# Fused image-and-text block on one core: early expert tiles after five pairs, router columns in two matrices, opening transfers in two waves

## The chip, the cores and the metric

The kernel runs on one core of a Trainium2 chip. The metric is device time in microseconds (us) of one execution. Engines are named as in the profile: PE (TensorE, its weight loads as PEld), ACT (ScalarE), DVE (VectorE), POOL (GpSimd), SP (SyncE, which here only issues transfers).

## The reference

Sixteen sequences of 192 tokens of width 256, all fp32. The first 64 tokens of a sequence are image patches times a matrix plus a bias and a position row, the other 128 are text.

```
h = concat(patches @ W + b + pos, txt)                        # 16 x 192 x 256
x = layernorm(h)
q, k, v = x @ Wq + bq, x @ Wk + bk, x @ Wv + bv               # 16 heads of 16
scores = where(|i - j| <= half, q k / 4, -1e30)               # half from the last two rows of h and alpha
h = h + (softmax(scores) v @ W_o per head) @ Wfc + bfc
x = layernorm(h)
logits = x @ Wr + br                                          # 8 experts
gate, e = max(softmax(logits)), argmax(logits)
h = h + gate * (gelu(x @ W1[e] + b1[e]) @ W2[e] + b2[e])      # one expert per token
```

## The kernel before, in words

**Two stages.** The front works on pairs of sequences, eight pairs. A pair is three tiles of 128 rows: the text of one sequence (T0), the text of the other (T1), and the two images (TI). Tokens then go to expert tiles: 31 tiles of 128 slots, each of one expert. Each tile gathers its rows from DRAM, turns them (`turn_tokens`, L782), runs `up` (L810, two halves of 16 matmul records each), a gelu on ACT and `down` (L826, 16 records), and scatters the result to the output. `W1` of a tile (1 MB) comes from DRAM into one of four slots.

**Order in the front.** A pair has six steps j; a step k = 6P + j covers half the heads of one tile: `scores(k)` on PE into banks 0 to 3, `maxes` on DVE, `exps` on ACT, PE turns the probabilities (`turn_probs`, keys TR), DVE and ACT copy them, and two steps later `values(k)` (keys PV) multiplies them with v. Every other piece of PE work is a fill, placed by the table `FILLS` (L71) in slot A, B or C of a step: IMG the patch matrix, XT the turned normalised rows, K, Q, V, TT and ONT turns of the attention output, FC the output matrix, XF the turned rows of the second layernorm, LG the logits, RK the ranks of tokens in their experts. The third number of an entry is the shift of the pair: LG in step 5 is that of the pair before. Results go to a ring of banks 4 to 7; a fill waits until its bank's previous user, four keys back in the ring, is drained. Each engine runs the same order and waits in order.

**The router.** After FC, DVE adds the residual (`residual`, L1156) and takes mean and variance; POOL makes 1/sqrt and writes the normalised row (`normalise_new`, L1429); SP writes rows to DRAM; PE turns them (XF: 2 transposes per tile, ACT copies), multiplies them with Wr (LG: 12 matmul records per pair), and `route` (L1175) on DVE makes logits, maximum, expert. `place_tokens` (L1200) computes slots and gates two pairs later, and `enter` (L1436) on POOL writes them to a table in DRAM with three indirect transfers. `place_tokens` waits for the table writes of the pair before, since `meta` and `slot_i` exist once.

**Early tiles.** After six pairs are in the table (`EARLY_PAIRS`, L44) five tiles can be filled entirely; `COUNT`, `count_tiles`, `write_tiles` and `early_rest` on DVE in steps 1 to 3 of the last pair find them, SP reads their slots (`tile_meta`, L506) and W1, and POOL gathers four of them. Their turns and `up` begin when the attention's last step is nearly through, mixed with the last fills (`LAST`, L86, with a ring of two banks). The other 26 tiles need the whole table; `late_table` writes their experts, SP reads their slots and then the W1 of tile 5 and on.

**The opening.** SP and ACT issue all first transfers at once: w_tok 768 KB, last rows 32 KB, text 256 KB, patches 384 KB and constants 283 KB, and behind them position, biases, 640 KB of distances, the next patches, q/k/v weights 768 KB and the output weights. PE runs 14 matmuls on ones (L594) until the first patches are there.

## Time and profile before

| | |
|---|---|
| median of 3 runs | 579.27 us (578.5 to 579.87) |
| profiled execution | 578.08 us, its span 576.0 us |
| PE busy | 540.7 us (94%) |
| DVE busy | 302.8 us (53%) |
| ACT busy | 266.3 us (46%) |
| POOL busy | 197.8 us (34%) |
| granted TensorE clock over the span | 0.988 |

Busy times of an engine are shares of the span. In a timeline row the first number is the start, the second the time from there to the end of the last instruction of the group; matmuls overlap, so what a group costs is the distance to the start of the next group. A number in brackets is the idle time of the engine just before, and what ended it.

### The profile page before, as it was taken

How to read it: one execution, taken by the hardware profiler on the slowest of the kernel's cores; microseconds unless marked ns; L12 is line 12 of the kernel's file. 1: busy time of each engine (PE TensorE's matmuls, PEld its weight loads, DVE VectorE, ACT ScalarE, POOL GpSimd, SP SyncE). 2: the span in 40 equal slices, each digit the busy share in tenths (PEclk: the TensorE clock that was granted, in tenths of full speed). 3: DMA queues.
4: the chain of work that ended last, by engine and by line, in shares of the span. 5: the costliest groups of instructions: out<-in, count | busy, mean ns of one | idle time of the engine just before them, and what ended most of it. 6: DMA issues, size and time to landing. Idle time of an engine off the chain costs nothing.

```text
span 576.0 us, 16672 instructions
## 1 busy us (share of the span) xinstructions
PE 540.7 (94%) x6199; PEld 458.3 (80%) x6200; DVE 302.8 (53%) x865; ACT 266.3 (46%) x863; POOL 197.8 (34%) x240
## 2 busy tenths in 40 slices
PE   6989999999999999999999899799999999999992
PEld 3758788778787787877866798689999999999981
DVE  4667886977878869778789435211111111111110
ACT  1356574765765647646656454133333333333330
POOL 4540441631723615317124344312222222222211
PEclk8999999999999999999999999999999999999997
DMA  7290323023113222330131932495556566556200
GB/s 253 86 351 15 103 61 104 26 43 108 38 33 102 45 60 78 51 108 24 26 103 26 373 77 95 145 389 173 180 186 207 192 215 211 196 195 209 83 11 0
DMA packets 27520, 71.73 MB, mean 125 GB/s; under 512 B 9455, under 2 KB 15344, under 8 KB 22210
## 3 DMA queue, kind: packets, MB, share of 16 engines
q1 hardware_dynamic: 22146, 57.99, 31.0%
q0 software_dynamic: 4736, 11.31, 6.3%
q10 hardware_dynamic: 576, 1.58, 0.8%
q8 instruction: 43, 0.70, 0.5%
q14 instruction: 19, 0.16, 0.1%
HBM read 58.95 MB, written 10.59 MB: 121 GB/s over the span
## 4 chain that ended last, share of the span: by engine, by line
PE 74%; DVE 10%; DMA 5%; ACT 4%; issue 2%; SPq 1%; POOL 1%; DVEq 0%; POOLq 0%
PE bank L821 17%; PE bank L836 16%; PE bank L629 7%; PE bank L733 5%; PE bank L615 4%; PE bank L709 4%; PE bank L634 3%; ACT prob L924 3%; PE bank L756 3%; PE bank L655 3%; DMA slot_table<-meta,slot_i 2%; PE bank L701 2%; PE bank L738 2%; PE bank L645 2%; DMA w_sb<-in_w 2%
## 5 line engine op out<-in xcount | busy, mean ns | idle before, releaser
L924 ACT ACTIVATE prob<-bank,nmax 128x192 f32<-128x192 f32 (+1 forms) x384 | 130.3, 430 | 89.4 <-DVE nmax L1133 89.4
L1000 ACT ACTIVATE hidT<-bank,w_sb 128x128 f32<-128x128 f32 x248 | 70.6, 368 | 146.6 <-PE bank L821 146.6
L821 PEld LDWEIGHTS bank<-tokT,w_sb 128*128 128x128 f32 x992 | 115.5, 192 | 7.0 <-issue 4.9
L821 PE MATMUL bank<-tokT,w_sb 128*128 128x128 f32 x992 | 116.8, 276 | 4.4 <-DMA w_sb<-in_w 3.2
L836 PE MATMUL bank<-w_sb,hidT 128*128 x496 | 112.9, 380 | 2.3 <-DVE y_sb L1364 2.3
L836 PEld LDWEIGHTS bank<-w_sb,hidT 128*128 128x128 f32 x496 | 91.8, 190 | 14.4 <-issue 3.3
L1133 DVE TENSOR_REDUCE nmax<-bank 128x2 f32<-128x384 f32 (+1 forms) x192 | 85.1, 506 | 26.5 <-PE bank L709 21.2
L1489 POOL DMA_INDIRECT out<-y_sb,tmeta x31 | 31.1, 1004 | 138.8 <-DVE y_sb L1364 137.5
L1271 DVE COPY tokT<-bank 128x256 f32<-128x256 f32 x31 | 13.2, 425 | 90.2 <-PE bank L789 90.2
L733 PE MATMUL bank<-cst,prob 128*128 128x128 f32 x384 | 57.2, 281 | 2.6 <-ACT probT L931 1.9
L629 PE MATMUL bank<-xT,wqkv_sb 128*128 128x128 f32 x384 | 52.2, 280 | 4.0 <-DVE probT L1142 1.6
L733 PEld LDWEIGHTS bank<-cst,prob 128*128 128x128 f32 x384 | 42.5, 141 | 12.7 <-ACT probT L931 4.0
L629 PEld LDWEIGHTS bank<-xT,wqkv_sb 128*128 128x128 f32 x384 | 46.4, 192 | 7.1 <-DVE probT L1142 2.3
L1431 POOL TENSOR_SCALAR rstd<-mv 128x1 f32<-128x1 f32 x24 | 5.6, 235 | 130.5 <-DVE mv L1167 130.5
L1140 DVE COPY probT<-bank 128x384 f32<-128x384 f32 x96 | 49.5, 546 | 1.5 <-PE bank L733 1.4
L1364 DVE SCALAR_TENSOR_TENSOR y_sb<-bank,tmeta,y_sb 128x256 f32<-128x256 f32 x31 | 15.0, 485 | 60.7 <-PE bank L836 60.5
L1449 POOL DMA_INDIRECT rows_sb<-rows_scratch,tmeta x31 | 30.5, 982 | 16.3 <-issue 8.4
L1433 POOL TENSOR_SCALAR hx<-hx,mv,rstd 128x256 f32<-128x256 f32 x24 | 29.8, 1242 | 2.5
L1422 POOL TENSOR_SCALAR xhat<-h,mv,rstd 128x256 f32<-128x256 f32 x24 | 29.4, 1234 | 1.0
L615 PE MATMUL bank<-w_sb 128*128 128x256 f32 x96 | 24.9, 414 | 4.5 <-DMA w_sb<-in_patches 4.5
L1442 POOL DMA_INDIRECT slot_table<-meta,slot_i x24 | 24.2, 1010 | 12.4 <-DVE seen L1215 6.3
L615 PEld LDWEIGHTS bank<-w_sb 128*128 128x128 f32 x96 | 19.4, 208 | 7.7 <-DMA w_sb<-in_patches 5.0
(185 smaller groups left out, 724.2 us busy)
## 6 DMA issues: line engine op xcount, KB each, us to landing
w_sb<-in_w SPq DMA_DIRECT2D x31, 1028.0 KB, 4.8
w_sb<-in_w SPq DMA_DIRECT2D x8, 1024.0 KB, 5.0
rows_scratch<-hx SPq DMA_DIRECT2D x16, 256.0 KB, 2.0
w_sb<-in_patches SPq DMA_DIRECT2D x1, 2304.0 KB, 8.6
h<-in_txt SPq DMA_DIRECT2D x16, 128.0 KB
rows_scratch<-hx SPq DMA_DIRECT2D x16, 128.0 KB, 2.6
b_bc<-in_b SPq DMA_DIRECT2D x1, 1024.0 KB, 11.1
w_sb<-in_w_tok ACTq DMA_DIRECT2D x2, 384.0 KB, 4.7
```

The source lines that it names most:

```text
L615: last = mm(ps[:, 0:D], patch_sb[:, P, k, :], wtok_sb[:, k, :], start=(k == 0), stop=(k == KD - 1))
L629: last = mm(dst, wqkv_sb[:, k, c + 128 * m:c + 128 * m + 128], xT[:, k, 128 * t:128 * t + 128], start=(k == 0), stop=(k == 1))
L733: last = nc.tensor.transpose(ps[:, 128 * c:128 * c + 128], prob[:, k % 2, g, 128 * c:128 * c + 128], eye)
L821: last = mm(up_ps[r][n][:, 128 * (f % 4):128 * (f % 4) + 128], w1_sb[:, c, k * FF + 128 * f:k * FF + 128 * f + 128], tokT[:, r, k, :], sta ...
L836: last = mm(dst, hidT[:, r, k, :], w2_sb[:, bass.ds(e, 1), k, :].rearrange("p a n -> p (a n)"), start=(k == 0), stop=(k == FT - 1))
L924: last = a_(prob[:, k % 2, g, c], S[g][:, c], ACT.Exp, bias=nmax[:, g, i:i + 1])
L1000: last = a_(hidT[:, r, f, :], up_ps[r][n][:, 128 * (f % 4):128 * (f % 4) + 128], ACT.Gelu, bias=w1_sb[:, c, 2 * FF + f:2 * FF + f + 1])
L1133: v.tensor_reduce(nmax[:, g, :], S[g][:, 0:2 * n].rearrange("p (a n) -> p a n", a=2), AXX, ALU.max, negate=True).then_inc(maxed, 1)
L1140: last = v.tensor_copy(probT[:, g, :], bank_of(key)[:, 0:384])
L1433: q.tensor_scalar(hx[:, t, D:2 * D], hx[:, t, 0:D], mv2[:, t, 0:1], rstd2[:, t:t + 1], ALU.subtract, ALU.mult).then_inc(xf_ready, 1)
L1449: q.indirect_dma_start(rows_sb[:, t, :], None, rows_dram[0:EARLY_BATCHES * SEQ, :] if early else rows_dram, bass.IndirectOffsetOnAxis(ap=t ...
L1489: q.indirect_dma_start(out, bass.IndirectOffsetOnAxis(ap=tmeta[:, u, 0:1], axis=0), y_sb[:, r, :], None, bounds_check=TOK - 1, oob_is_err= ...
```

## The change

**Router.** XF and LG are gone from PE, and the copies of XF from ACT. Wr is put as 8 extra columns beside Wv (V fills are 264 wide), and Wfc times Wr as 8 extra columns beside Wfc (FC fills are 264 wide); one new fill WU of 16 matmul records in pair 0 makes the latter product and two constant rows, and POOL makes `wr_bias` for it. V's eight columns are scaled back by the standard deviation (`r_old`, DVE, 3 per pair), FC's are added (`r_raw`, DVE, 3 per pair), and POOL's new `logits` (6 small operations per pair, behind `new_rstd` of TI and ahead of its `normalise_new`) corrects for mean, bias and 1/sqrt. POOL also makes `std1`, one small operation per pair. `route` on DVE loses its first operation and its place: it ran before the drain of IMG, and now runs after it, at the end of step 5, waiting for POOL's `logits_ready`.

**Early tiles.** They are found after five pairs, in the second last pair; SP reads their slots there, and POOL gathers all five there. Two of them are turned (TK) as fills of the last pair. W1 of tiles 0 and 1 is issued after PV of step 41 is filled, that of 2 and 3 after the last Q. `up` of tile 0 moves ahead of the last turns of probabilities, and gelus of tile 0 ahead of the last copies on ACT. `meta`, `slot_i` and the table's semaphore are doubled. POOL's `enter` of the last two pairs goes ahead of the scatter of tile 0.

**Opening.** 24 matmuls on ones instead of 14. SP waits for the second text after constants, ACT after w_tok, before they issue the rest.

```diff
-EARLY_PAIRS, EARLY_TILES = 6, 5
+EARLY_PAIRS, EARLY_TILES = 5, 5
-    (0, "C"): [("ONT", T1, -1), ("XF", T0, -1), ("RK", 0, -2)],
+    (0, "C"): [("ONT", T1, -1), ("RK", 0, -2)],
-    (3, "C"): [("XF", T1, -1), ("K", T0, 1), ("XT", TI, 1)],
+    (3, "C"): [("K", T0, 1), ("XT", TI, 1)],
-    (5, "A"): [("XF", TI, -1), ("V", T0, 1)], (5, "C"): [("LG", 0, -1), ("IMG", 0, 2)],
+    (5, "A"): [("V", T0, 1)], (5, "C"): [("IMG", 0, 2)],
...
+        r += {(0, "B"): [("V", 0, TI)], (0, "C"): [("IMG", 1, 0), ("WU", 0, 0)],
+              (2, "C"): [("WF", 0, 0), ("WF", 0, 1)]}.get((j, slot), [])
-    if slot == "C" and j == 1 and P == NP - 1:
+    if slot == "C" and j == 1 and P == NP - 2:
         r.append(("COUNT", 0, 0))
+    if P == NP - 1:
+        r += {(3, "C"): [("TK", 0, 0)], (4, "B"): [("TK", 1, 0)]}.get((j, slot), [])
...
             sp.dma_start(cst[:, :], const).then_inc(const_in, 16)
+            sp.wait_ge(text_in[1], 16)
             sp.dma_start(posb_bc[:, :], pos.partition_broadcast(128)).then_inc(pos_in, 16)
...
-            for i in range(14):
+            for i in range(24):
                 mm(bank[0][:, :]..., ones_b[:, :], wide_ones, start=True, stop=True)
...
-                        last = mm(ps[:, 0:D], xT[...], wqkv_sb[:, k, 2 * D:3 * D],
+                        last = mm(ps[:, 0:DE], xT[...], wqkv_sb[:, k, 2 * D:3 * D + E],
+                if kind == "WU":
+                    pe.wait_ge(weights_in, 80)
+                    pe.wait_ge(wr_ready, 1)
...
-                        last = mm(ps[:, 0:D], onT[:, t, k, :], wf_sb[:, k, :], start=(k == 0), stop=(k == 1))
+                        last = mm(ps[:, 0:DE], onT[:, t, k, :], wf_sb[:, k, :], start=(k == 0), stop=(k == 1))
...
-            values(STEPS - 2)
+            fill(("TT", L, T1))
             pe.wait_ge(early_ready, 1)
-            turn_tokens(0, 0)
...
             up(0, 0, 0, 0)
+            values(STEPS - 2)
+            turn_probs(turns(STEPS - 1, False) + turns(STEPS - 1, True))
+            up(0, 0, 1, 0)
             values(STEPS - 1)
-            fill(("XF", L, T0))
             fill(("ONT", L, T1))
+            up(1, 1, 0, 1)
             fill(("RK", L - 1, 0))
-            up(0, 0, 1, 0)
             fill(("TT", L, TI))
             fill(("FC", L, T1))
-            up(1, 1, 0, 1)
+            up(1, 1, 1, 1)
             fill(("ONT", L, TI))
+            def last_rows():
+                fill(("FC", L, TI))
+                turn_tokens(2, 2)
+            down(0, 0, e, last_rows)
...
             act.dma_start(wtok_sb[:, lo:hi, :], w_tok[:, lo:hi, :]).then_inc(tok_in[c], 16)
-            act.dma_start(cols[:, 2:6], b_qk).then_inc(const_in, 16)
+            act.wait_ge(text_in[1], 16)
+            act.dma_start(cols[:, 2:8], b_qk).then_inc(const_in, 16)
...
-                drained_inc(last, key)
+                drained_inc(v.tensor_scalar(r_old[:, P % 2, t, :], bank_of(key)[:, D:DE], std1[:, P % 3, t:t + 1], None,
+                                            ALU.mult), key)
...
+                wait(dve, logits_ready, P)
+                v.tensor_tensor(r_raw[:, t, :], bank_of(key)[:, D:DE], r_old[:, P % 2, t, :], ALU.add)
                 last = v.tensor_tensor(hx[:, t, 0:D], bank_of(key)[:, 0:D], hb[:, P % 2, t, :], ALU.add)
...
-            def route(key):
-                await_filled(dve, key)
-                lg = v.tensor_tensor(r_lg[:, :, :], ...)
+            def route(P):
+                dve.wait_ge(logits_ready, P + 1)
                 link(v.tensor_reduce(r_mx[:, :], r_lg[:, :, :], AXX, ALU.max))
...
                 for key in fills(P, j, "C"):
                     drain(key)
+                if j == 5 and P:
+                    route(P - 1)
...
-                if P == NP - 1:
+                if P == NP - 2:
                     if j == 1:
                         await_drained(dve, ("COUNT", 0, 0))
                         count_tiles()
...
+            def logits(P):
+                pc(q.tensor_tensor(r_dm[:, :], mv2[:, :, 0], mv1[:, P % 3, :, 0], ALU.subtract))
+                pc(q.tensor_tensor(r_t[:, :, :], each(r_col), wide(r_dm[:, :]), ALU.mult))
+                pc(q.tensor_tensor(r_t[:, :, :], r_raw[:, :, :], r_t[:, :, :], ALU.subtract))
+                pc(q.tensor_tensor(r_t[:, :, :], r_t[:, :, :], each(r_bias), ALU.add))
+                pc(q.tensor_tensor(r_t[:, :, :], r_t[:, :, :], wide(rstd2[:, :]), ALU.mult))
+                wait(pool, onehot_ready, P)
+                q.tensor_tensor(r_lg[:, :, :], r_t[:, :, :], each(br_bc[:, :]), ALU.add).then_inc(logits_ready, 1)
...
+                if P == NP - 2:
+                    for t, n in ((T0, 16), (T1, 16), (TI, 32)):
+                        pool.wait_ge(rows_out[t], n * EARLY_PAIRS)
+                    for s in range(EARLY_TILES):
+                        gather(s, s, s)
...
-            normalise_new(NP - 1, TI)
-            enter(NP - 2)
-            tile(0, 0)
+            new_rstd(NP - 1, TI)
+            logits(NP - 1)
+            enter(NP - 2)
+            normalise_new(NP - 1, TI)
             enter(NP - 1)
+            scatter(0, 0, 0)
```

## Rows read from the trace of the kernel before

**Rows 1.** Windows: a steady pair, the last pair, the passage to the expert tiles.

```profile
core 0: us, PE busy (x) PEld busy (x) DVE busy (x) ACT busy (x) POOL busy (x), PEclk, DMA share, GB/s
...
211.87:250.68 38.81, 37.99 (x579) 30.29 (x580) 30.63 (x89) 23.64 (x76) 15.97 (x21) 1.00 0.27 64
...
289.00:322.70 33.70, 31.21 (x534) 23.58 (x533) 29.07 (x92) 21.98 (x71) 12.81 (x17) 1.00 0.35 119
...
322.70:379.35 56.65, 49.91 (x410) 44.90 (x409) 20.39 (x81) 20.63 (x61) 21.77 (x24) 1.00 0.53 172
```

**Rows 2.** Windows: the opening.

```profile
0.00:10.90 10.90, 5.36 (x14) 1.84 (x15) 2.82 (x14) 1.49 (x2) 3.54 (x11) 0.91 0.74 251
...
10.90:16.20 5.30, 5.28 (x14) 4.04 (x14) 3.69 (x18) 0.00 (x0) 3.59 (x4) 0.55 0.82 254
```

**Rows 3.** Timeline of PE, opening: start, us, operation, idle before.

```profile
1.03 5.36 PE L594 MATMUL bank<-ones_b 128*128 128x512 bf16 x14 [1.03 <-DVE ones_b L1035]
10.92 5.20 PE L615 MATMUL bank<-w_sb 128*128 128x256 f32 x12 [4.53 <-DMA w_sb<-in_patches]
...
17.36 3.81 PE L629 MATMUL bank<-xT,wqkv_sb 128*128 128x128 f32 x32 [0.35 <-ACT xT L954]
...
33.94 0.41 PE L620 MATMUL bank<-cst,xhat 128*128 128x128 f32 x2 [2.25 <-POOL xhat L1422]
```

**Rows 4.** Transfers issued: queue, count, KB, median us to landing.

```profile
wqkv_sb<-in_w_qkv ACTq DMA_DIRECT2D x1, 768.0 KB, 8.3
```

**Rows 5.** Timeline of PE in a steady pair.

```profile
224.98 0.55 PE L733 MATMUL bank<-cst,prob 128*128 128x128 f32 x3 [0.29 <-ACT probT L931]
...
236.28 0.38 PE L659 MATMUL bank<-cst,hx 128*128 128x128 f32 x2
236.50 1.06 PE L629 MATMUL bank<-xT,wqkv_sb 128*128 128x128 f32 x8
...
249.27 1.40 PE L665 MATMUL bank<-wr_sb,xfT 128*128 128x8 f32 x12
250.53 2.84 PE L615 MATMUL bank<-w_sb 128*128 128x256 f32 x12
```

**Rows 6.** Timeline of DVE in the same pair, from route to step 2.

```profile
213.14 0.18 DVE L1189 TENSOR_TENSOR r_oh<-cst,r_ix 128x24 bf16<-128x24 f32 x1
214.60 0.42 DVE L1092 TENSOR_TENSOR h<-bank,posb_bc 128x256 f32<-128x256 f32 x1 [1.28 <-PE bank L615]
...
216.18 1.95 DVE L1133 TENSOR_REDUCE nmax<-bank 128x2 f32<-128x384 f32 x4 [0.43 <-PE bank L709]
...
222.33 1.95 DVE L1133 TENSOR_REDUCE nmax<-bank 128x2 f32<-128x384 f32 x4
...
227.48 1.95 DVE L1133 TENSOR_REDUCE nmax<-bank 128x2 f32<-128x384 f32 x4 [0.20 <-PE bank L709]
```

**Rows 7.** Page, costliest groups: busy, mean ns of one, idle before.

```profile
L1431 POOL TENSOR_SCALAR rstd<-mv 128x1 f32<-128x1 f32 x24 | 5.6, 235 | 130.5 <-DVE mv L1167 130.5
```

**Rows 8.** Timeline of DVE in the last pair: the count's first operation, and what follows it.

```profile
301.44 0.14 DVE L1242 TENSOR_SCALAR t_num<-bank 1x8 f32<-1x8 f32 x1
...
302.87 0.26 DVE L1151 RECIPROCAL rinv<-bank 128x16 f32<-128x16 f32 x1
```

**Rows 9.** Timeline of PE in the passage.

```profile
337.45 1.03 PE L655 MATMUL bank<-wf_sb,onT 128*128 128x256 f32 x4
...
347.56 0.18 PE L672 MATMUL bank<-r_oh,upper_b 128*128 128x24 bf16 x1
...
347.76 3.70 PE L836 MATMUL bank<-w_sb,hidT 128*128 x16
351.30 3.73 PE L821 MATMUL bank<-tokT,w_sb 128*128 128x128 f32 x32
...
374.60 3.81 PE L821 MATMUL bank<-tokT,w_sb 128*128 128x128 f32 x32 [2.44 <-DMA w_sb<-in_w]
```

**Rows 10.** Timelines of DVE and POOL: the last pair's slots and table writes.

```profile
353.01 0.17 DVE L1206 TENSOR_SCALAR tok_f<-tok_f 128x3 f32<-128x3 f32 x1 [4.55 <-DMA slot_table<-meta,slot_i]
...
354.65 0.98 POOL L1442 DMA_INDIRECT slot_table<-meta,slot_i  x1 [6.31 <-DVE seen L1215]
```

More of the change, by code:

```diff
@@ L435, in __call__, with table_written, gather_count @@
                 (wait_apart if apart else wait)(self.eng, self.s, self.base + self.n)
+        def table_written(eng, pairs):
+            for i in range(2):
+                eng.wait_ge(table_out[i], 48 * ((pairs + 1 - i) // 2))
+        def gather_count(s, t):
+            if isinstance(s, int) and s < EARLY_TILES:
+                return 16
+            return s * 4 if t == 0 else (s - t) * 4 + 16
         def ln2_count(P, t):
@@ L960, in drain @@
                     last = a_(onT[:, t, :, :], two, ACT.Copy)
-                if kind == "XF":
-                    last = a_(xfT[:, t, :, :], two, ACT.Copy)
                 drained_inc(last, key)
@@ L1391, in _ @@
             tokens(5, 1)
-            tile(4, 0, 0, 4, ahead=False)
+            tile(4, 0, 4, 4, ahead=False)
             tokens(6, 0)
@@ L1457, in _ @@
                 add_bias(0, t)
+            pool.wait_ge(const_in, 32)
+            pool.wait_ge(proj_in, 32)
+            for k in range(2):
+                last = q.tensor_scalar(wr_bias[:, k, :], wqkv_sb[:, k, 3 * D:3 * D + E], bfc_col[:, k:k + 1], None,
+                                       ALU.mult)
+            last.then_inc(wr_ready, 1)
             pc(q.memset(vals[1][:, :, :, :, :], 1.0))
@@ L1479, in _ @@
                 if P:
+                    new_rstd(P - 1, TI)
+                    logits(P - 1)
                     normalise_new(P - 1, TI)
@@ L1561 @@
         "w_fc": rows(L0_attn_Wfc),
+        "w_fct": rows(A(L0_attn_Wfc).T),
         "b_fc": A(L0_attn_bfc),
```

239 lines of the change are left out of this document (130 added, 109 removed).

## The prediction, made before the changed kernel was run

> **What bounds the kernel now.** I read the page's busy shares first, then windows by stage, then timelines of each engine. PE is busy 94% of the span, and in a steady pair 37.99 of 38.81 us [rows 1]: there PE is the bound, nearly. The last pair is looser (31.21 of 33.70), and the passage to the expert tiles loosest, 49.91 of 56.65, so 6.7 us idle. After 379.35 the expert tiles run back to back on PE, and nothing in them changes. The opening is a stage of its own: PE waits 4.53 us for the first patches and then runs twelve matmuls in 5.20 us [rows 3], at a granted clock of 0.55 [rows 2], which is mostly the 1.2 GHz level; warm, the same twelve take 2.84 [rows 5].
>
> One thing does not show in busy shares. From the first maximum of step 0 (216.18) to that of step 2 (227.48, idle 0.20 before it) DVE has no gap worth the name [rows 6], and PE's only waits of the pair lie there (0.29 at 224.98 [rows 5], and 0.32 in step 1). So PE and DVE share the bound in steps 0 and 1.
>
> The sum is made against the profiled execution, 578.08 us (span 576.0 and 2.1 around it); it lies 1.2 under the median of the runs, 579.27, which I add back at the end.
>
> **The opening.** By 10.9 us 251 GB/s x 10.9 = 2.74 MB had moved [rows 2] when the patches were complete; the first wave alone is 768+256+384+283+32 KB = 1.76 MB. During the missing 0.98 MB the queues run at their full rate, by the average of the row 3.9 us; but the first microseconds of it are start-up, so I take 2.6: patches at 8.3. The 24 matmuls on ones: the 14 took 5.36 us [rows 3], which is eleven at 0.43 us (512 columns at 1.2 GHz) and three at half that; ten more at 0.215 end at 8.2. PE then idles hardly at all ahead of IMG, keeps 2.4 GHz, and IMG ends near 11.0 instead of 16.1: 5.1 us. The next gate is wqkv, now issued about 7.7 (text landed, plus b_qk's issue). It took 8.3 us among everything [rows 4]. Bounds: K starts at 12.4 if nothing delays it (the rest of PE's path, as before), at 16.4 if it again takes 8.3. I take 13.0, against 17.36 [rows 3], since less than half the bytes are ahead of it: -4.4 (bounds -1.0 to -5.0). Position rows, distances and biases arrive by the same reckoning before their users, which also move by 4.4 only.
>
> WU adds 16 records. LG's twelve cost 250.53 - 249.27 = 1.26 us [rows 5], so 1.7 us, all on PE, behind IMG of pair 1. DVE drains WU before it takes the statistics of pair 1, for whose rows PE already waits 2.25 us at 33.94 [rows 3], so WU finds no cover there. The extra POOL operation adds some 0.3, hidden or not; I take +1.7 in all. Opening: -2.7.
>
> **Per pair, on PE.** LG removes 1.26, three XF 0.22 each (236.50 - 236.28 [rows 5]) 0.66: together 1.92. V and FC have 24 records a pair, each 8 columns wider than 256; at 2.84 us less overlap, 2.69/12 = 0.22 us for 256 columns, that is 0.007 each, 0.16. Net -1.76. The Trainium skill (TensorE: Matmul & The Clock Gate, Back-to-back issue gap) gives an isolated matmul of up to 64 columns a gap of about 25 ns; by that, LG's twelve would be worth 0.3 us and each pair 0.96 less than I count. The row shows 0.105 us each with fresh 128-column weights, and the row decides.
>
> **Per pair, on DVE.** Before, route ran while PE did IMG: DVE then still idled 1.28 us before the image rows [rows 6]. Now it comes behind the image rows, in the way of step 0. Its six operations, each waiting for the one before at 0.18 (the last is at 213.14 [rows 6]), are 1.1 us. From the image rows' start to the first maximum was 216.18 - 214.60 = 1.58, of which 0.42 image rows, 0.43 idle, 0.73 normalising the output; now it is 0.42 + 1.1 + 0.73 = 2.2. So DVE enters its gapless stretch 0.62 later relative to PE, 0.13 of which a small gap behind the maxima takes up: 0.5 lost. XF of T0 lies inside that stretch and saves nothing there. From stretch to stretch the period falls by 1.54 (LG, two XF, less the columns) - 0.5 = 1.0 us. Bounds: 0.3 (the new small DVE operations, six of at most 0.18, all land on the path) and 1.76 (DVE finds slack). There are five such boundaries, pairs 1 to 6: -5.0; pair 0 pays +0.1 for its columns.
>
> Does route wait for POOL? `logits` needs TI's residual, which is done about when the XF of T1 is issued, 236.3 [rows 5]; new_rstd takes 0.9, six operations of 0.235 [rows 7] plus 0.1 hand-over 2.0, or 7.4 if each were as long as a whole normalised tile (1.24). So between 240 and 245, well ahead of IMG's end, which moves to 252. The cover is gone only if an operation takes over 2.2 us. ACT loses three copies, POOL gains 2 us of 39: neither bounds.
>
> **Last two pairs.** The count and its tables go from pair 7 to pair 6. In pair 7 the count holds DVE from 301.44 to 302.87, 1.43 us [rows 8], in the stretch without slack; tables in step 2 are mostly hidden, early_rest (0.5) is not. In pair 6, with statistics of pair 7 still to do, the same costs about +1.6; the boundary to pair 7 has no IMG, route is there in the path before and after, so it gains only 0.3. Pair 6: +1.3. Pair 7 loses 1.3 of waits for the count, 0.5 at its step 1 (Q's bank is now free one drain sooner), LG 1.26 and some 0.1 net of XF against the two TK: -3.2. Together -1.9. The five gathers (about 1.3 each) keep POOL 6.4 us at the end of pair 6, when it idled; SP's five slot reads (4.9) end about when V of pair 7 is to be placed, which is needed two steps later.
>
> **The passage.** I lay out PE's new order from 322.7 with the pieces' own lengths: half an `up` 1.78, `down` 3.54 - 0.1 (351.30 - 347.76 [rows 9]), turns 0.2 to 0.4. The register load before `up` (0.9) stays. One new wait comes: the second turn of probabilities needs the bank of PV, which ACT empties behind tile 0's gelu (1.5 us): 1.0. FC of TI starts at 338.2, 0.7 later than at 337.45 [rows 9]. Behind it stand half a `down`, a turn and `up` of tile 2: RK at 344.8, against 347.56. Residual 1.0, POOL 2.9 and route 1.1 end at 344.4, in time; result(0) stands behind route on DVE, so the next `down` waits 1.1 us. From there to up(5) stand four downs, two ups and two turns, 4 x 3.45 + 2 x 3.57 + 0.4 = 21.3, plus one result latency of 0.7: 344.8 + 1.1 + 22.0 = 367.9, against 374.60. Is its W1 there? Before, place_tokens stood 4.55 us for the table writes of the pair before, and the last writes began at 354.65 [rows 10]; doubled buffers remove that: writes begin 349, landing 355, W1 issued 360, landed 365 to 367 by the same steps as before. So the 2.44 [rows 9] goes (it is inside the 6.7 gained at up(5)), and 0.7 of idle ahead of up(6), less 0.2 of turns: -7.2 at up(6). Bounds: -2 (only 1.9 of removed XF and LG; the waits stay) to -9.
>
> **Sum.** -2.7 + 0.1 - 5.0 - 1.9 - 7.2 = -16.7: 561.4 for this execution, 562.5 for the median; I say 562.
>
> **The rivals.**
> (a) DVE is not the bound: pairs give PE's full 1.76. For: busy 30.63 of 38.81. Against: the gapless stretch. 5 x 0.76 and about 1 in the last two: 557.
> (b) The second wave comes late: wqkv takes 8.3 or more and the position rows hold TI. The opening gains 1 at most and WU eats it: 566. For: each transfer in the opening took 8 to 11 us. Against: fewer bytes in flight.
> (c) The passage keeps its waits, because W1 of tile 5 now shares queues with slot reads and gathers as before, or ACT's order costs more than 1.0: 567.
> (d) The early part doesn't do what it says: gathers land so late that TK holds PE in pair 7. It would need them over 14 us late (done near 291, used near 305); price some 3 us: 565.
> (e) Slower than before: the clock. PE lost 2.4 GHz after idling 4.53 us in the opening and kept it over 2.44 in the passage. WU and the later rows lengthen the wait of 2.25 to about 2.9, and it may fall there, in pair 0. At the lower level work takes twice as long, so each us of it costs one more; 16.7 us of PE work at 1.2 GHz eat the whole gain, and one pair of it (38) makes 562 + 38 = 600. For: 2.9 lies between the two cases. Against: in the opening it came back after some 5 us of work, which would cost 2.6.
>
> **How the numbers follow.** Forecast 0.42, (a) 0.22, (b) 0.17, (c) 0.12, (d) 0.03, (e) 0.04. (a) and (c) are worked from bounds of -1.76 and -2; (b) and (c) together give 571, (a) with the full 9 of the passage 555. The range is 555 to 570. A measurement of this kernel tells 0.2% (1.2 us) from no change. All but (e) are faster by more; of (e) I give three quarters to slower, and mishaps that lose less share the rest: faster 0.95, same 0.02, slower 0.03.
>
> **What would show it.** IMG near 8.4 with its twelve in about 2.8 us at clock 1.00; K by 13; a PE wait ahead of XT at 2.3 or more; steady period near 37.8 (37.05 for (a)), with DVE gapless from the image rows to step 2; waits of pair 6 near 1.5 to 2, of pair 7 under 1.5; up(5) without a wait for W1. Wrong if the period is 38.5 or more, if the opening gives nothing, or if the expert tiles lose their rhythm of 7.2 us.

## The result, and the profile after

The changed kernel takes 574.47 us (median of four runs, 573.8 to 574.78) against 579.57 for the kernel before on the same chip: a ratio of 0.9899, 95% interval 0.9868 to 0.9929. The direction was right and the size was not: 5 us gained instead of 17, and 574.47 lies outside the range of 555 to 570. The profiled execution took 574.78 us, span 572.8, against 576.0.

PE's busy time fell from 540.7 to 530.9 us, but the span by only a third of that. Page of the changed kernel, busy times and the granted clock by slices of 14.3 us:

```profile
PE 530.9 (93%) x6081; PEld 445.3 (78%) x6082; DVE 304.3 (53%) x907; ACT 262.5 (46%) x842; POOL 210.7 (37%) x299
...
PEclk9799999999999999999999999999999999999998
```

The one 7 stands in the second slice: the loss lies in the opening. Timeline of PE there (start, time, operation, idle before), to be held beside [rows 3]:

```profile
8.87 2.86 PE L650 MATMUL bank<-w_sb 128*128 128x256 f32 x12 [1.07 <-DMA w_sb<-in_patches]
...
20.90 5.50 PE L664 MATMUL bank<-xT,wqkv_sb 128*128 128x128 f32 x32 [7.16 <-DMA wqkv_sb<-in_w_r]
...
34.18 0.95 PE L676 MATMUL bank<-wqkv_sb,w_sb 128*128 128x8 f32 x8
34.99 0.59 PE L679 MATMUL bank<-wqkv_sb,ones_f 128*128 128x8 f32 x4
35.44 0.59 PE L682 MATMUL bank<-w_sb,ones_f 128*128 128x8 f32 x4
35.96 0.38 PE L742 MATMUL bank<-mask_rows,eye_b 32*32 32x384 bf16 x16
...
40.74 0.41 PE L655 MATMUL bank<-cst,xhat 128*128 128x128 f32 x2 [2.09 <-POOL xhat L1468]
...
54.23 0.60 PE L691 MATMUL bank<-cst,oT 128*128 128x128 f32 x4
```

The image projection starts at 8.87 instead of 10.92 and is warm (2.86 us for twelve instead of 5.20). Then PE waits 7.16 us, and the wait ends with w_r, the router's columns. K's 32 records take 5.50 instead of 3.81, WU 1.78 (34.18 to 35.96). The first turn of the attention's output, which is at 46.15 in the kernel before, is at 54.23. Windows of the changed kernel (us, busy times of the engines with instruction counts, granted clock, DMA share, GB/s), beside [rows 1, 2]:

```profile
8.87:12.64 3.77, 2.86 (x13) 2.20 (x13) 2.79 (x11) 1.49 (x2) 3.29 (x5) 1.00 0.48 84
12.64:20.90 8.26, 1.10 (x7) 0.69 (x7) 2.97 (x17) 0.94 (x3) 2.83 (x5) 0.80 0.96 316
20.90:26.30 5.40, 5.40 (x33) 5.40 (x34) 3.14 (x8) 0.63 (x2) 3.31 (x6) 0.68 0.20 54
41.50:45.40 3.90, 3.90 (x63) 2.45 (x48) 1.95 (x4) 1.56 (x6) 3.57 (x5) 0.57 0.96 370
224.09:261.40 37.31, 36.19 (x560) 28.13 (x560) 30.49 (x94) 22.69 (x74) 17.51 (x27) 1.00 0.28 66
```

Two things are to be seen. While PE waits, the DMA engines are 96% busy at 316 GB/s. And the clock falls twice, once in the long wait, once behind the wait at 40.74. The transfers (queue, count, KB, us from issue to landing) of the changed kernel, beside [rows 4], and their issue on ACT:

```profile
wqkv_sb<-in_w_qkv ACTq DMA_DIRECT2D x1, 768.0 KB, 9.5
...
wqkv_sb<-in_w_r ACTq DMA_DIRECT2D x1, 8.0 KB, 11.9
```

```profile
8.27 0.63 ACTq L957 DMA_DIRECT2D wqkv_sb<-in_w_qkv  x1
8.93 0.62 ACTq L958 DMA_DIRECT2D wqkv_sb<-in_w_r  x1
```

The attention weights (768 KB) are issued at 8.27 and land at 17.8; w_r lands at 20.8. In the kernel before, the weights were issued at 2.1 and landed at 10.4, long before K.

**The account.** All differences are of the two profiled executions, at landmarks on PE. To the first oT turn (46.15, now 54.23): +8.1, forecast -2.7. From there to the ranks at the head of pair 6 (258.03, now 261.40): -4.7, forecast -4.9. From there to the start of the passage (322.70, now 325.1, the end of the last turn before the oT turn): -1.0, forecast -1.9. The passage to `up` of tile 6: -5.6, forecast -7.2. The expert tiles: 196.65 both times. The sum is -3.2, forecast -16.7. (The medians differ by 5.1: the profiled execution of before, 578.08, lies 1.5 under the median of 579.57, that of after 0.3 over.)

The steady pair is 37.31 us long instead of 38.81 [rows 1]. But of the four pair periods between the ranks at 109.35 and 261.40 two are 37.3 and two are 38.60 and 38.82. Those two hold pauses in which PE stands for 0.8 us though it waits for nothing that the profile shows ("issue"). Timeline of the changed kernel, all engines, in the first of them:

```profile
129.94 0.63 ACT L968 ACTIVATE prob<-bank,nmax 128x128 f32<-128x128 f32 x2 [1.61 <-issue]
130.08 1.24 POOL L1482 TENSOR_SCALAR hx<-hx,mv,rstd 128x256 f32<-128x256 f32 x1
130.91 0.27 PEld L801 LDWEIGHTS bank<-probT,v_even 128*17 128x17 f32 x4 [1.01 <-issue]
130.93 0.43 PE L801 MATMUL bank<-probT,v_even 128*17 128x64 f32 x4 [0.85 <-issue]
131.09 0.42 DVE L1173 TENSOR_REDUCE nmax<-bank 128x2 f32<-128x256 f32 x1 [0.52 <-remote]
```

And in the second:

```profile
205.70 1.41 DVE L1173 TENSOR_REDUCE nmax<-bank 128x2 f32<-128x256 f32 x4
...
206.65 0.30 PE L797 MATMUL bank<-probT,v_even 128*17 128x128 f32 x3 [0.83 <-issue]
```

PE is the engine that stands in both. DVE stands 0.52 us in the first and works through the second; POOL works through both. The two cost 2.8 us, and three smaller ones in pair 7 (0.18, 0.18 and 0.66) another 1.0. The profiled execution of before has none between 102.79 and 322.70.

### The profile page after: what moved, and what is told of

The parts are those of the page before. It is cut to its first block, busy times and chain, and to the rows that moved or that the text cites. A ratio compares the mean times of both kernels' runs of the same rounds, so it can differ in the third digit from the quotient of the medians.

```text
span 572.8 us, 16473 instructions
## 1 busy us (share of the span) xinstructions
PE 530.9 (93%) x6081; PEld 445.3 (78%) x6082; DVE 304.3 (53%) x907; ACT 262.5 (46%) x842; POOL 210.7 (37%) x299
## 4 chain that ended last, share of the span: by engine, by line
PE 73%; DVE 13%; ACT 6%; DMA 3%; issue 2%; POOL 1%; SPq 0%; DVEq 0%; ACTq 0%; POOLq 0%
PE bank L865 19%; PE bank L880 19%; PE bank L664 6%; PE bank L774 5%; ACT prob L968 4%; PE bank L669 3%; PE bank L650 3%; PE bank L750 3%; DVE nmax L1173 3%; PE bank L797 3%; PE bank L702 3%; DMA wqkv_sb<-in_w_r 2%; PE bank L742 2%; PE bank L779 1%; PE bank L801 1%
## 5 line engine op out<-in xcount | busy, mean ns | idle before, releaser
L664 PE MATMUL bank<-xT,wqkv_sb 128*128 128x128 f32 x384 | 53.9, 286 | 9.1 <-DMA wqkv_sb<-in_w_r 7.2
L664 PEld LDWEIGHTS bank<-xT,wqkv_sb 128*128 128x128 f32 x384 | 48.0, 197 | 12.5 <-DMA wqkv_sb<-in_w_r 7.4
L669 PE MATMUL bank<-wqkv_sb,xT 128*128 128x264 f32 x96 | 25.4, 387 | 0.0
L702 PE MATMUL bank<-wf_sb,onT 128*128 128x264 f32 x96 | 25.4, 387 | 0.0
```

The costliest lines, as they stand in the source:

```text
L664: last = mm(dst, wqkv_sb[:, k, c + 128 * m:c + 128 * m + 128], xT[:, k, 128 * t:128 * t + 128], start=(k == 0), stop=(k == 1))
L669: last = mm(ps[:, 0:DE], xT[:, k, 128 * t:128 * t + 128], wqkv_sb[:, k, 2 * D:3 * D + E], start=(k == 0), stop=(k == 1))
L702: last = mm(ps[:, 0:DE], onT[:, t, k, :], wf_sb[:, k, :], start=(k == 0), stop=(k == 1))
```

## The experiments

Sixteen kernels were run. Each ratio is to runs of the kernel before on the same chip in the same session; changes of landmarks are read from the one profiled execution of each. These executions differ by more than the edits, in the clock of the opening and in the pauses: one_buffer, one_wave, result_first and pool_late have the same instructions up to the first oT turn, and reach it at 44.43, 45.30, 45.99 and 47.27.

### Who holds the opening: the small transfer, its queue, or the wait before it

k_gate gives w_r a semaphore of its own; K waits for the attention weights alone. wr_ahead issues w_r first, and K waits for both. one_wave takes both waits for the text away.

```diff
# k_gate
-    act.dma_start(wqkv_sb[:, :, 3 * D:3 * D + E], w_r).then_inc(proj_in, 16)
+    act.dma_start(wqkv_sb[:, :, 3 * D:3 * D + E], w_r).then_inc(wr_in, 16)
-                    pe.wait_ge(proj_in, 32)          # ahead of K
+                    pe.wait_ge(proj_in, 16)
+                        pe.wait_ge(wr_in, 16)        # ahead of V
# one_wave
-            sp.wait_ge(text_in[1], 16)
-            act.wait_ge(text_in[1], 16)
```

> The changed kernel with one edit: the router matrix's transfer gets a semaphore of its own, and K no longer waits for it, only V and GpSimd do. Theory A (the second wave's small-piece transfer, landing 11.9 us after issue, holds PE 7.16 us and drops the clock): wqkv landed at 17.8, so K starts at about 17.9 instead of 20.9; PE's idle before K is 4.1 to 4.5 us. If the clock still falls, the 32 matmuls take 5.5 us and the total gains 3 us (571.5); if it stays, 3.8 us and the total gains 4.7 (570). Rival B (the opening is paced by GpSimd and VectorE, K is slack): under 1 us, 574.

> The changed kernel with the router matrix's transfer issued ahead of the q/k/v weights on the same queue, both still gating K. Theory A1 (its 256 pieces of 32 bytes are slow wherever they stand): lands some 9 to 12 us after 8.3, and wqkv behind it is not faster: K at 20 to 21, 574. Theory A2 (it is late only because it stands behind 768 KB): it lands at 12 to 14 and K starts with wqkv at about 18: 571.

> The changed kernel without the two waits for the text, so that all first transfers are issued at once, the router matrix last on ScalarE's queue; 24 matmuls on ones stay. Theory A (issuing the q/k/v weights 6 us later costs more than the patches gain): patches land near 11, clock may fall in the 3 us of idle before; K starts at 14.5 to 17.5 instead of 20.9 and the total gains 3 to 6 us: 568.5 to 571.5. Rival C (the waves help and only the router matrix hurts): K at 20 or later, 574 or more.

k_gate: 571.68 us, ratio 0.9849 (0.983 to 0.9868). wr_ahead: 573.97, 0.9874 (0.9856 to 0.9893). one_wave: 566.21, 0.9762 (0.9737 to 0.9787). Timelines of PE in k_gate and in one_wave:

```profile
8.76 2.86 PE L651 MATMUL bank<-w_sb 128*128 128x256 f32 x12 [0.29 <-DMA w_sb<-in_patches]
...
17.59 6.09 PE L665 MATMUL bank<-xT,wqkv_sb 128*128 128x128 f32 x32 [3.84 <-DMA wqkv_sb<-in_w_qkv]
```

```profile
10.26 2.86 PE L649 MATMUL bank<-w_sb 128*128 128x256 f32 x12 [1.73 <-DMA w_sb<-in_patches]
14.36 1.13 PE L663 MATMUL bank<-xT,wqkv_sb 128*128 128x128 f32 x8
15.75 2.94 PE L663 MATMUL bank<-xT,wqkv_sb 128*128 128x128 f32 x24 [0.27 <-DVE h L1129]
```

Without w_r in its gate K starts 3.3 us sooner, at 17.59, and that is still no earlier than in the kernel before (17.36): the attention weights themselves are late, and w_r adds 3.3 on top. In wr_ahead w_r lands in 6.2 us instead of 11.9, but the weights behind it then take 11.3, and K starts at 20.13. So the loss cannot be ordered away inside the second wave. With the waits gone, the patches land 1.4 later (10.26), but K follows the image projection with next to no wait for its weights, at 14.36, 6.5 earlier than in the changed kernel and with the clock at full speed, and the oT turn is at 45.30, 8.9 before that of the changed kernel. The medians, of different sessions, say 8.3 (574.47 to 566.21), the ratios 7.9. The transfers and ACT's issue in one_wave:

```profile
wqkv_sb<-in_w_qkv ACTq DMA_DIRECT2D x1, 768.0 KB, 9.2
```

```profile
2.14 0.63 ACTq L955 DMA_DIRECT2D wqkv_sb<-in_w_qkv  x1
```

This is the cause of the loss: the wait moves the issue of the weights from 2.14 to 8.27, 6.1 us, and the time from issue to landing does not get shorter for it (9.5 against 9.2), so they land 6.4 us later.

The Trainium skill (DMA: Bandwidth & Descriptors, Queues, rings and completion order) has each DMA engine consume the descriptors of one ring in their order, without a promise that they finish in it. The two orders of the same two transfers fit that: w_r took 11.9 us behind 768 KB, 6.2 ahead of it.

### Which of the two waits, and do waves and warm-ups pay without the rest

sp_wave_only removes ACT's wait alone. before_waves is the kernel before with both waits and 24 warm-ups (and, as in the changed kernel, alpha issued ahead of the last rows), before_24 with 24 warm-ups only.

```diff
# sp_wave_only
-            act.wait_ge(text_in[1], 16)
# before_24, and with the two waits before_waves
-            for i in range(14):
+            for i in range(24):
```

> The changed kernel without ScalarE's wait for the text: q/k/v weights and router matrix go out at once, only SyncE's second wave waits. Base for comparison is the run with no waits at all, 566.2 us. Theory (SyncE's wave frees the patches, ScalarE's early issue saves K): patches near 9 to 10, K at 13 to 14, but distances, biases and position rows come 6 us later than without waits, so TI's rows and the masks may hold: 564 to 568. Rival (the late q/k/v weights were not the point, any second wave costs its 6 us): 570 or more.

> The kernel before with only the opening's edit: 24 matmuls on ones, second wave issued after the text. There K waits for wqkv alone. Theory A: IMG starts at 8.9 warm, K starts at 17.8 to 18.5 against 17.36 before, with an idle of 4 to 5 us ahead of it at which the clock falls again: the total is 0 to 3 us slower than before (580 to 582). Rival (what I predicted): K at 13, 4.4 us faster, 575.

> The kernel before with 24 warm-up matmuls and nothing else. If the warm-ups alone buy the clock of the image projection, its 12 matmuls take 2.9 instead of 5.2; K still waits for its weights at 17.4, so that the time is 579.3 to 580 (0). Rival: the clock kept up by them falls again while K waits, and K's 32 matmuls take over 5 instead of 3.8: 580.5 to 581.5. Stalls: if a shift of the instructions alone brings them, one or two of the pair periods of 38.8 are 39.6 or more here; if they belong to the changed pairs, all stay at 38.8.

sp_wave_only: 568.71, ratio 0.976 (0.9725 to 0.9795); K at 14.01. So it is ACT's wait that costs; SP's alone changes nothing that these runs resolve. before_waves: 582.37, 1.0028 (1.0008 to 1.0048), slower; before_24: 578.77, 0.9967 (0.9947 to 0.9988). Timeline of PE in before_waves, then two windows of before_24:

```profile
8.79 2.86 PE L616 MATMUL bank<-w_sb 128*128 128x256 f32 x12 [0.89 <-DMA w_sb<-in_patches]
...
15.91 6.35 PE L630 MATMUL bank<-xT,wqkv_sb 128*128 128x128 f32 x32 [2.08 <-DMA wqkv_sb<-in_w_qkv]
```

```profile
31.40:38.00 6.60, 6.29 (x75) 4.76 (x76) 3.50 (x8) 4.30 (x14) 4.35 (x5) 0.74 0.98 408
38.00:45.10 7.10, 6.68 (x94) 5.39 (x93) 4.17 (x10) 4.86 (x14) 0.00 (x0) 1.00 0.53 204
```

In before_waves K starts 1.45 us earlier than in the kernel before, but its 32 records run at the lower clock and take 6.35 instead of 3.81, so the start is given back; the clock falls again behind the wait for pair 1's rows, and the oT turn is 3.7 later. By the ratio the kernel is only 1.6 us slower than the kernel before; the profiled execution, 583.66, is one of the slowest of its twelve. The weights took 7.7 us here, against 9.5 in the changed kernel. The second wave of the changed kernel also holds w_r on ACT's queue and another 256 KB (the turned Wfc) on SP's; no run separates what each of these adds. In before_24 K starts 2.7 us earlier (14.70) and the oT turn only 1.05 (45.10): behind the wait of 1.89 for pair 1's rows the mean clock is 0.74 over 6.6 us, while it did not fall behind the 2.25 of the kernel before. The forecast carried a start of K through to the end one for one; here 40% of it arrived. How much arrives differs by execution, though: this one was the slowest of its twelve (580.16), and the median gained 1.9 us by the ratio.

### Warm-ups once the waits are gone

warm_14 is one_wave with 14 warm-ups; gate_route is one_wave with k_gate's and route_ahead's edits (below); gate_14 is gate_route with 14 warm-ups.

> one_wave with 14 warm-up matmuls instead of 24. Two questions. Clock: in one_wave the image projection's 12 matmuls took 2.86 us straight behind the warm-ups; with a gap before them, as in the kernel before (12 in 5.20), they should take 5.2 and K, which waits for the attention weights at 14.3, start at 14.3 to 16.1: 0 to +2.0, so 566.2 to 568.2. Stalls: the changed program has up to three pauses of 0.7 to 0.9 us in which all engines stop near 130, 206 and 320 us, and the kernel before has none. If they depend on where the instructions lie in the program, ten matmuls less move or remove them: clean pairs without a long one give up to -2.5 and the RK landmarks show it. If they belong to the pairs' new work, they stay at the same steps of the same pairs.

> The changed kernel with three edits: no wait for the text ahead of the two queues' later transfers, K's first matmul gated on the attention weights alone (V's on the router's columns), and the route of the pair before ahead of the last drain of a pair instead of behind it. If the opening's loss is the two waits of the opening together, each edit adds to the others: the transfers alone gave 566.2 (one_wave), the route 565.8; the gate adds only what K then still waits for behind the attention weights, K at 13 to 14 either way, so 0 to -0.8: 565.0 to 565.8. Rival: the gate on K starts it before the clock is back and the next waits eat it: 565.8 to 567. Clean pair periods 37.1.

> gate_route with 14 warm-up matmuls: the same edits, the instructions shifted by ten matmuls. Beside gate_route it repeats the pair warm_14 to one_wave: if the warm-ups are worth 0 to 2.0 through the clock, 565 to 568; if the pauses move or go, the pair periods of 37.1 show it: all of them at 37.1, 563 to 565.5.

warm_14: 567.12, ratio 0.9776 (0.9745 to 0.9806). gate_14: 565.45, 0.9746 (0.9712 to 0.978). gate_route: 564.35, 0.9742 (0.9704 to 0.978), the lowest time here: 10 us under the changed kernel and 15.7 under the kernel before; route_ahead (below) has the same ratio within its interval. Each time 14 warm-ups are 1 us slower than 24, inside the intervals. The traces show the mechanism: with 14 PE idles 3.7 us ahead of the patches in warm_14 and the image projection takes 5.49 us (K at 17.09, oT turn 48.75), with 3.3 in gate_14 it takes 4.38 (K at 15.87, oT turn 45.98, as in gate_route, 45.86). K's own gate adds next to nothing once w_r is issued early: K starts at 14.13 with it and 14.36 without.

With 24 the clock is not safe either. wu_later and pool_late (below) open exactly as one_wave does, and in their profiled executions the image projection ran cold. Timelines of PE in pool_late and in result_first, which also opens as one_wave does:

```profile
1.03 6.70 PE L628 MATMUL bank<-ones_b 128*128 128x512 bf16 x24 [1.03 <-DVE ones_b L1072]
9.83 4.54 PE L649 MATMUL bank<-w_sb 128*128 128x256 f32 x12 [2.10 <-DMA w_sb<-in_patches]
```

```profile
1.04 7.70 PE L628 MATMUL bank<-ones_b 128*128 128x512 bf16 x24 [1.04 <-DVE ones_b L1072]
10.25 2.86 PE L649 MATMUL bank<-w_sb 128*128 128x256 f32 x12 [1.52 <-DMA w_sb<-in_patches]
...
32.51 0.41 PE L654 MATMUL bank<-cst,xhat 128*128 128x128 f32 x2 [2.09 <-POOL xhat L1466]
```

Where the warm-ups were done sooner, PE idled 2.1 us and lost the clock; where they took longer, it idled 1.5 and kept it. The same holds for the wait for pair 1's rows: behind the 2.09 at 32.51 in result_first the mean clock is 0.74 over 6.5 us, behind the 2.08 at 33.34 in one_wave, the same program up to there, it stays at 1.00. Of the 17 profiled executions that have this wait (1.89 to 2.26 us) the clock falls behind it in 13; before, one_wave, gate_14 and one_buffer are the four where it does not.

### Pauses

They are not the new work in the pairs. before_24, whose only edit is ten matmuls ahead of everything, has a period of 40.60 us (101.75 to 142.35) among three of 38.80, where the kernel before has 38.83; before_waves has 40.12 in the same place. There it is DVE that stands, while PE goes on until it needs DVE. Timeline of DVE in before_24:

```profile
119.57 0.56 DVE L1140 COPY probT<-bank 128x384 f32<-128x384 f32 x1 [1.85 <-PE bank L733]
```

In the kernels of the changed program they come 18 to 22 us behind the ranks at the heads of pairs 2 and 4, and most have a third in pair 7: one_wave loses 1.8 and 0.9, warm_14 0.9 and 0.7, gate_14 1.4 and 0.9, gate_route 0.4 and 0.3. Ten matmuls less left them in the same pairs, but the first one changed the engine: in warm_14 and gate_14 PE waits for DVE there (0.59 and 0.68) instead of standing by itself. In its profiled execution gate_route had 2.0 us less of them than one_wave. In the first pause of the changed kernel the DMA queues are nearly empty, and no instruction transfer is under way (the nearest lie in 126 to 128 and 132 to 134). What stops an engine stays open. That the program's length alone can bring it is likely, since both kernels of the old program with ten matmuls more have it and the one without does not, but it rests on one profiled execution of each.

### Which engine sets a pair

pe_extra adds eight 128-column matmuls where the logits stood, behind V of TI. dve_extra adds two reductions of 128x256 ahead of the ranks. pool_late repeats one of POOL's products seven times. route_ahead puts `route` back ahead of the drain of IMG. All on one_wave.

```diff
# pe_extra
+                    if t == TI and P:
+                        for k in range(8):
+                            last = mm(ps[:, 384:512], xT[:, k % 2, ...], wqkv_sb[:, k % 2, ...], start=True, stop=True)
# dve_extra
+                    for k in range(2):
+                        v.tensor_reduce(spare[:, k:k + 1], wf_sb[:, k, 0:D], AXX, ALU.max)
                     take_ranks(key)
# pool_late
+                for _ in range(8):
                     pc(q.tensor_tensor(r_t[:, :, :], each(r_col), wide(r_dm[:, :]), ALU.mult))
# route_ahead
                for key in fills(P, j, "C"):
+                    if j == 5 and P and key[0] == "IMG":
+                        route(P - 1)
                     drain(key)
```

> one_wave with eight more 128-column matmuls in every pair but the last, where the logits' twelve stood before (behind V of TI). Eight such cost 1.16 us of PE by K's record in a steady pair. If PE bounds that part of the pair, as the forecast has it, the clean period goes from 37.3 to 38.5 (+1.16) and the run from 566.2 to 573.4 (6.2 pairs' worth: pair 0 to 6 have them). Rival: DVE bounds there too and PE's work is partly covered: +0.6 or less a pair, 570 or less.

> one_wave with two more reductions of 128x256 on DVE (0.35 to 0.42 us each, together 0.75) in every pair from the third, ahead of the ranks, that is inside the stretch from step 0 to step 2 that had no gap in the kernel before. If DVE shares the bound there, as the forecast has it, the clean period goes from 37.3 to 38.0 and the run from 566.2 to 570. Rival: the changed pair has slack on DVE there (the measured -1.5 lies nearer PE's -1.76 than the forecast's -1.0): +0.2 a pair or less, 567.

> one_wave with the first 24-column product of the logits on GpSimd repeated seven times (0.31 us apart, so the logits are ready 2.2 us later in every pair). In the pairs the forecast calls the steps on GpSimd covered: the period stays at 37.3. In the passage DVE's route of the last pair waited 2.60 us for them, and result(0) and the second down stand behind it: the wait ahead of down(1) grows from 1.3 by 2.2, and the run goes from 566.2 to 568.4. Rival: the passage has slack of its own behind (tile 5's weights set the start of up(5)), so 566.2 to 566.8.

> The changed kernel without both waits for the text (566.2 us), with VectorE's route put ahead of the drain of IMG again, where it stood before the change. My prediction's term says that its place costs 0.5 us a pair because VectorE has no slack from there to step 2: clean steady period from 37.31 to 36.8 to 37.05 (TensorE's own 37.05), 1.3 to 2.5 us faster in all, and the waits of 0.49 and 0.46 shrink. Rival (these waits come from ring positions and ScalarE's copies, not from route): period stays 37.31, 566.

**pe_extra**: 577.59, ratio 0.9927 (0.9898 to 0.9956). The clean period is 39.11 instead of 37.32, +1.79. My price was wrong: the trace writes two records for one fp32 matmul, so that eight are sixteen records. Timeline of PE in pe_extra, with V's and the added ones in one row each:

```profile
212.99 1.05 PE L668 MATMUL bank<-wqkv_sb,xT 128*128 128x264 f32 x4
213.88 1.95 PE L672 MATMUL bank<-wqkv_sb,xT 128*128 128x128 f32 x16
215.66 0.60 PE L782 MATMUL bank<-cst,prob 128*128 128x128 f32 x4
```

213.88 to 215.66 is 1.78, and the period grows by 1.79: in step 5 PE is the bound to the last hundredth.

**dve_extra**: 572.76, ratio 0.9847 (0.9817 to 0.9876). The period is 37.98, +0.66, for two operations that take 0.65 (215.85 to 216.50 in the timeline of DVE):

```profile
215.85 0.73 DVE L1279 TENSOR_REDUCE spare<-wf_sb 128x1 f32<-128x256 f32 x2
216.50 0.17 DVE L1232 TENSOR_TENSOR r_pos<-bank,cst 128x24 f32<-128x24 f32 x1
```

So DVE is the bound just as fully in step 0. (The profiled execution is the fastest of the eight, 5.4 under the median; the ratios to the kernel before put the edit at 4.9 us, six periods of 0.66 make 4.0.) A pair has no one bottleneck: PE's work cost its whole length where it was put, in step 5, and DVE's where it was put, in step 0. What DVE's work costs in step 5 or PE's in step 0 was not run.

**route_ahead**: 565.81, ratio 0.9735 (0.9704 to 0.9767). The clean period is 37.12, 0.20 less. That is the price of route's new place.

**pool_late**: 573.45, ratio 0.9847 (0.9816 to 0.9878). The steady period stays at 37.32, so POOL is covered there, as forecast. At the end it is not, and three things pay: pair 7 itself grows by 2.1 in this execution, where PE waits 2.69 us at 312.24, for rows of V whose placing SP issued at 302.76 and which took 9.3 us to land; the ranks of pair 7 come 2.0 later; and the way from there to `up` of tile 6 is 2.2 longer, at whose end now stands a wait for W1. I had expected 2.2 in all. Whether the late V is an effect of the edit or of this execution is not shown; the ratios put the whole edit at 4.9 us.

### The passage

wu_later moves WU from IMG of pair 1 to ahead of XT, where PE waits. result_first puts the result of tile 0 ahead of the last `route`. one_buffer makes the table's entries wait for the writes of the pair before, as with single buffers. All on one_wave.

```diff
# wu_later
-        (0, "C"): [("IMG", 1, 0), ("WU", 0, 0)],
+        (0, "C"): [("IMG", 1, 0)],
+    if P == 0 and (j, slot) == (1, "C"):
+        r = [("WU", 0, 0)] + r
# result_first
-            route(NP - 1)
             result(0, 0, 0, 0)
+            route(NP - 1)
# one_buffer
                 wait(dve, table_out[P % 2], 48 * (P // 2))
+                wait(dve, table_out[1 - P % 2], 48 * ((P + 1) // 2))
```

> The changed kernel without both waits for the text (566.2 us) and with fill WU moved from step 0 to step 1 of pair 0, ahead of the XT for which PE waits 2.08 us for GpSimd. Theory (WU's 16 records, 1.8 us, lie wholly on the path in step 0 and would lie in that wait in step 1): 1.5 to 1.9 us faster, 564.5; the wait ahead of XT shrinks to about 0.3. Rival (GpSimd's chain only moves with it): 566.

> The changed kernel without both waits for the text (566.2 us), with VectorE's result of tile 0 ahead of the last route, in the 2.6 us in which it waits for GpSimd's logits. Theory (TensorE's 1.34 us ahead of down of tile 1 is that order): the wait goes, 1.0 to 1.3 us faster, 565. Rival (the ranks then come later and hold TensorE instead): 566.

> one_wave in which the table's entries of a pair wait for the writes of the pair before as they did before the change (the buffers stay double, the wait is as with single ones). The forecast gave the doubled buffers the 2.44 us of up(5)'s wait for its weights: up(5) then starts 1.5 to 2.5 us later, and the run is at 568 to 569. Rival: the writes of the last pair but one are done in time in the new order (they are issued once the last pair's logits are through), so nothing changes: 566.2, and the 6.8 us of the passage came from PE's order alone.

wu_later: 568.84, ratio 0.9777 (0.9752 to 0.9801), no gain. The wait for pair 1's rows is gone, but WU itself waits 1.73 us for its ring bank, which ACT empties. From K to the oT turn it takes 31.35 us, against 31.65 in pool_late, whose opening lost the clock in the same two places: 0.3 gained, not 1.5. result_first: 569.06, ratio 0.9786 (0.9755 to 0.9818), no gain that the runs resolve either. In its trace the 1.33 ahead of `down` of tile 1 goes and 0.34 comes back as a wait for W1; the way from the last ranks to `up` of tile 6 is 28.24 us against 28.92 in one_wave, so 0.7 is kept.

one_buffer: 571.67, ratio 0.9836 (0.9806 to 0.9867). DVE stands 3.40 us for the table writes again (4.55 in [rows 10]), and the way from the last ranks to `up` of tile 6 is 31.56 us (337.93 to 369.49) against 28.92 in one_wave. Timeline of PE at its end:

```profile
369.49 0.71 PE L864 MATMUL bank<-tokT,w_sb 128*128 128x128 f32 x4 [1.45 <-DMA w_sb<-in_w]
```

So the doubled buffers are worth 2.6 us of the passage by the traces, and with single ones the wait for W1 is back. The ratios say 4.3, with intervals of 0.3% each; the profiled execution is the fastest of its six.

## Why the prediction was wrong

**The opening: the step that failed** (-2.7 forecast, +8.1 measured: 10.8 of the 13.5 us missed). Its first half held: the patches landed at 8.87 (forecast 8.3), and the image projection ran warm in 2.86 us. What failed is "I take 13.0 ... since less than half the bytes are ahead of it". 13.0 means that weights issued at 7.7 land in 5.3 us. No kernel here did that: the 768 KB took 7.3 to 9.5 us from issue to landing (11.3 behind w_r in wr_ahead), in one wave (8.3 before, 9.2 in one_wave) as in two (7.7 in before_waves, 9.5 in the changed kernel). So holding the issue back by 6.1 us delayed the landing by 5.5 and 6.4, and the forecast had counted on it to become 3 us shorter. While they travel the engines are 96% busy with the second wave. This was rival (b), at 0.17, and even it was too mild, for two more terms:

- w_r was never priced: b_qk's issue was counted, the 8 KB in K's gate were not. It adds 3.3 us (k_gate).
- The idle that the second wave makes is paid twice, since the clock falls in it: K's 32 records +1.7 here, +2.3 in k_gate. Rival (e) had this mechanism, but looked for it only at the wait for pair 1's rows. The clock fell there too: +1.3 between 40.74 and 54.23, clock 0.57. But it fell there in 13 of 17 profiled executions, of kernels with one wave as well, so this part is no cost of the change that these runs show; the profiled execution of before was one of the four without it.

The 10.8 us are K's start (7.9: 3.3 for w_r and 4.6 for the weights themselves), K's records (1.7) and the second fall of the clock (1.3). WU cost 1.78, as forecast (1.7). Two small slips of the working changed little: by its own terms the 24 matmuls end at 8.5, not 8.2, and the upper bound of K is 7.7 + 8.3 = 16.0, not 16.4. K started at 20.90, outside its bounds.

**Pairs.** The structure held and a size was off. -1.0 per boundary was forecast, -1.50 measured. The 0.5 that route's new place was to cost is 0.20 by route_ahead, which leaves 37.12 where PE's full -1.76 would give 37.05; XF of T0, which "saves nothing there", saved 0.15 of its 0.22: 1.54 + 0.15 - 0.20 is the 1.5. That DVE and PE share the bound was right: pe_extra and dve_extra show both, to the hundredth. Five boundaries at -1.5 are -7.5; the pauses took 2.8 of it, and the total of -4.7 met the forecast of -4.9 by luck, by two errors that cancel. Steady DVE, beside [rows 6]:

```profile
219.32 0.42 DVE L1131 TENSOR_TENSOR h<-bank,posb_bc 128x256 f32<-128x256 f32 x1 [1.17 <-PE bank L650]
219.66 0.17 DVE L1220 TENSOR_REDUCE r_mx<-r_lg 128x3 f32<-128x24 f32 x1
...
220.61 0.18 DVE L1226 TENSOR_TENSOR r_oh<-cst,r_ix 128x24 bf16<-128x24 f32 x1
...
221.33 1.94 DVE L1173 TENSOR_REDUCE nmax<-bank 128x2 f32<-128x384 f32 x4
```

From the image rows to the first maximum it is now 2.01 us, not the 2.2 forecast: route's six operations are packed into 1.05, and the old gap of 0.43 is gone.

**Last two pairs**: -1.0 for -1.9, and the pauses are 1.0. The count does cost pair 6, where no IMG stands, but half of what was forecast: its period is 37.09 against 36.47, +0.6 for +1.3. Pair 7 without its pauses gains 2.6 for 3.2. These two misses cancel as well.

**Passage**: -5.6 for -7.2. The order was laid out well: the ranks of pair 7 come 22.2 us after its start, forecast 22.1. Behind them, PE's waits in the changed kernel are these:

```profile
349.00 3.71 PE L880 MATMUL bank<-w_sb,hidT 128*128 x16 [1.34 <-DVE y_sb L1408]
...
367.72 1.99 PE L880 MATMUL bank<-w_sb,hidT 128*128 x8 [0.73 <-DVE y_sb L1408]
...
371.49 3.73 PE L865 MATMUL bank<-tokT,w_sb 128*128 128x128 f32 x32
375.06 0.38 PE L830 MATMUL bank<-cst,rows_sb 128*128 128x128 f32 x2
376.15 1.04 PE L865 MATMUL bank<-tokT,w_sb 128*128 128x128 f32 x7 [0.70 <-DVE tokT L1315]
```

1.34 was forecast as 1.1 and 0.73 as 0.7; the wait for W1 (2.44 in [rows 9]) is gone. Missing are 0.1 before the ranks, 1.1 from there to `up` of tile 5 (24.2 us, forecast 23.1: 0.3 of it the longer waits, the rest lengths that I had rounded down), and 0.4 behind it, since the idle of 0.7 ahead of `up` of tile 6, which the forecast struck out, is still there. POOL's chain behind the last residual took 2.8 us, forecast 2.9.

**The rivals.** (a), DVE not the bound: refuted by dve_extra, though its period of 37.05 was nearer to 37.31 than the forecast's 37.8. (b) decided the run. (c) no in the main: the wait for W1 is gone and the passage gained 5.6, not 2; one wait of 0.7 stayed. (d) no: no TK waited. (e) right in kind, in two places, some 3 us, of which 1.3 is not the change's own.

**What the failed step alone is worth.** one_wave is the change without its second wave: 566.2. Its pauses in the five boundaries are 2.7 again; without them it would stand at 563.5, 1.5 from the forecast of 562. That is partly luck again: up to the oT turn one_wave gained 0.9 where 2.7 was forecast, and the pairs without pauses gained 7.5 where 4.9 was.

## What to carry to other kernels

A wait that delays one queue to clear the way for another is priced first by its own length: what it holds back lands later by all of that, unless a trace shows that the transfer itself becomes shorter. Here the patches gained 1.4 us and the weights lost 6.4. Then comes each transfer in the gate, however few bytes it has. Price an idle of PE together with the work behind it, since that work may run at half the clock; a warm-up whose clock is lost again in the next wait buys little (before_waves). And when a pair of engines shares a bound, ask for each operation in whose stretch it stands: there it counted in full, while POOL's added work outside both stretches cost the steady pair nothing.

One profiled execution is also a sample. Before a difference of 1 or 2 us between two traces is given to an edit, look whether other kernels with the same instructions show it too.

## What the runs showed of the hardware

- 8 KB in 256 pieces of 32 B took 11.9 us behind 768 KB on the same queue and 6.2 ahead of it, and in the latter case the 768 KB took 11.3 instead of 9.5. The Trainium skill (DMA: Bandwidth & Descriptors, Why small descriptors are slow (HBM only)) lets each descriptor carry a fixed overhead; no run here separates that from the queueing.
- 768 KB took 7.3 to 9.5 us from issue to landing in the opening, whether issued with everything (8.3 before, 9.2 in one_wave) or held back into a second wave (7.7 in before_waves, 9.5 in the changed kernel).
- The granted clock fell in or behind idles of PE of 7.16, 3.84, 2.10 and 2.08 us in the opening and behind one of 1.89 later (before_24), and did not fall behind one of 2.25 (before) nor 2.08 (one_wave). The length of the idle alone does not decide, and neither does the program: with the same instructions up to there, it fell behind 2.09 in result_first and not behind 2.08 in one_wave.
- A compute engine can stand for 0.2 to 1.9 us without a wait that the profile explains: PE in the changed kernel (0.85 and 0.83, with DVE going on in the second), DVE in before_24 (1.85, with PE going on). It recurs near the same place in kernels of the same program. What stops it is not known.
